# Layer 2's routed experts: tiles of 123 rows gathered by token number, the first weights loaded during the layer norm

## What was changed

An expert's block is now four tiles of 123 rows (492) in place of 512. The scatter of the tokens is gone: the layer norm's rows go to DRAM in token order during the norm, and each of an expert's four tiles is fetched by an indirect DMA of 128 rows that is given token numbers. Those numbers come from products of one-hot matrices: VectorE writes, for each tile of tokens, which of 123 rows (low) and which of 32 tiles (high) each token has, TensorE multiplies the two, and the shares are found by a second such product. The weights of experts 0 and 1 and the biases are requested during the layer norm, after the blanks of the output buffer; the blanks of the input buffer and one wait stage are gone. The weights w1 of later experts are requested when the products that read the old ones are done.

```diff
-        c.routed = (nc.dram_tensor("routed_in", (ROUTED + NP, D + 2), F32, kind="Internal").ap(),
+        c.routed = (nc.dram_tensor("routed_in", (NP, D), F32, kind="Internal").ap(),
...
-    room = -(-cap // P) * P
+    slot = -(-cap // rt)
...
+        w1 = s.sb("w1", [P, 2, KD, fh])
+        w2 = s.sb("w2", [P, 2, mh, D])
+        b1 = s.sb("b1", [P, ne, mh])
+        b2 = s.sb("b2", [P, 2, D])
...
-            layernorm(nc, "l2f_ln", c, x, xn[:, :, 0:D], xt, ahead=[
-                [(places_in[:, r:r + 8, :], blank[:]) for r in range(0, ne * room // P, 8)] +
-                [(tokens_out[:, r:r + 5, :], blank[:, 0:5, 0:D]) for r in range(0, T, 5)]])
+            layernorm(nc, "l2f_ln", c, x, xn, xt, ahead=[
+                [(tokens_out[:, r:r + G1, :], blank[:]) for r in range(0, T, G1)],
+                [(b1[:].rearrange("p e m -> p (e m)"), vec_cols(a[f + "b1"].rearrange("e n -> (e n)")))] +
+                [pair for e in range(2) for pair in (
+                    (w1[:, e], a[f + "w1"][e].rearrange("(k p) n -> p k n", p=P)),
+                    (w2[:, e], a[f + "w2"][e].rearrange("(k p) n -> p k n", p=P)),
+                    (b2[:, e], a[f + "b2"][e:e + 1, :].to_broadcast([P, D])))]],
+                kept=c.routed[0].rearrange("(p t) d -> p t d", p=P))
...
-            settle(nc, "l2f_settle", c, 0)
...
+                    link(dve.tensor_scalar(place[:], place[:], float(cap), -1.0, ALU.min, ALU.add))
+                    link(dve.tensor_scalar(whole[:], place[:], 1.0 / slot, None, ALU.mult))
+                    link(dve.scalar_tensor_tensor(out=low[:], in0=whole[:], scalar=-float(slot), in1=place[:], op0=ALU.mult,
+                                                  op1=ALU.add))
+                    link(dve.tensor_scalar(tmp[:], low[:], 0.0, None, ALU.is_lt))
+                    link(dve.scalar_tensor_tensor(out=low[:], in0=tmp[:], scalar=float(slot), in1=low[:], op0=ALU.mult,
+                                                  op1=ALU.add))
+                    link(dve.scalar_tensor_tensor(out=high[:], in0=tmp[:], scalar=-1.0, in1=whole[:], op0=ALU.mult, op1=ALU.add))
                     link(dve.tensor_tensor(one[:], one[:], over_mid(base[:], T), ALU.mult))
                     link(dve.tensor_reduce(tmp[:], one[:], AX, ALU.add))
-                    link(dve.scalar_tensor_tensor(out=place[:], in0=place[:], scalar=float(cap), in1=tmp[:],
-                                                  op0=ALU.min, op1=ALU.add))
-
-                    link(dve.tensor_tensor(place[:], place[:], behind[:], ALU.subtract))
-                    link(dve.tensor_tensor(place[:], place[:], kept[:], ALU.mult))
-                    link(dve.tensor_tensor(put[:], place[:], behind[:], ALU.add))
+                    link(dve.tensor_tensor(high[:], high[:], tmp[:], ALU.add))
+                    link(dve.scalar_tensor_tensor(out=low[:], in0=low[:], scalar=1.0, in1=kept[:], op0=ALU.add, op1=ALU.mult))
+                    link(dve.tensor_scalar(low[:], low[:], -1.0, None, ALU.add))
+                    dve.tensor_tensor(share[:], prob[:], kept[:], ALU.mult)
...
+                for e in range(2, ne):
+                    b = e % 2
+                    sp.wait_ge(hid_ps, (e - 1) * mh)
                     sp.dma_start(w1[:, b], a[f + "w1"][e].rearrange("(k p) n -> p k n", p=P)).then_inc(w_loaded[b], 16)
+                    sp.wait_ge(y_read, (e - 1) * rt)
...
-                for t in range(T):
-                    pool.indirect_dma_start(rows_in, bass.IndirectOffsetOnAxis(ap=put[:, t:t + 1], axis=0),
-                                            xn[:, t, :], None, bounds_check=ne * room + NP - 1, oob_is_err=True
-                                            ).then_inc(put_landed, 16)
-                pool.wait_ge(put_landed, 16 * T)
-                pool.sem_inc(put_done, 1)
...
+                def gather(e):
+                    if e >= 2:
+                        pool.wait_ge(turned, KD * (e - 1))
+                    for t in range(rt):
+                        pool.indirect_dma_start(rows[:, e % 2, t, :], None, tokens_in,
+                                                bass.IndirectOffsetOnAxis(ap=token[:, e * rt + t:e * rt + t + 1], axis=0),
+                                                bounds_check=NP - 1, oob_is_err=True).then_inc(rows_landed[e % 2], 16)
...
+                pool.wait_ge(c.loaded[0], c.n_loaded[0])
+                pool.wait_ge(tokens_set, 1)
+                for e in range(2):
+                    gather(e)
                 for e in range(ne):
+                    if e + 2 < ne:
+                        gather(e + 2)
...
+                def find(r, first, n):
+                    for g in range(T // G1):
+                        pe.wait_ge(marked, r * (T // G1) + g + 1)
+                        for t in range(g * G1, (g + 1) * G1):
+                            last = pe.matmul(py[0:slot, r, first * nh:(first + n) * nh], low_hot[:, t, :],
+                                             marks[:, t, first:first + n].rearrange("p v n -> p (v n)"), start=(t == 0),
+                                             stop=(t == T - 1), skip_group_check=True)
+                    last.then_inc(found_ps, 1)
...
+                find(0, 0, 2)
+                find(1, 2, 3)
+                pe.wait_ge(c.loaded[1], c.n_loaded[1])
                 turn_rows(0)
...
-                            last = pe.matmul(ph[:, m % 4, :], w1[:, b, k, m * P:(m + 1) * P], cols[:, b, k, :],
+                            last = pe.matmul(ph[:, m % 4, 0:room], w1[:, b, k, m * P:(m + 1) * P], cols[:, b, k, :],
...
+                link(dve.memset(found[:, 0:2], 0.0))
+                link(dve.memset(res[:], 0.0))
+                dve.wait_ge(lanes_set, 4)
+                for g in range(T // G1):
+                    ts = slice(g * G1, (g + 1) * G1)
+                    dve.tensor_tensor(low_hot[:, ts, :], over_last(low[:, ts], slot), over_mid(lane[:, 0:slot], G1), ALU.is_equal)
+                    link(dve.tensor_tensor(high_hot[:, ts, :], over_last(high[:, ts], nh), over_mid(lane[:, 0:nh], G1),
+                                           ALU.is_equal))
+                    dve.tensor_scalar(marks[:, ts, 0, :], high_hot[:, ts, :], lane_p[:, 0:1], None, ALU.mult)
+                    dve.tensor_tensor(marks[:, ts, 1, :], high_hot[:, ts, :], over_last(lane_t[:, ts], nh), ALU.mult
+                                      ).then_inc(marked, 1)
+                dve.wait_ge(found_ps, 1)
+                link(dve.tensor_copy(found[0:slot, 0:2].rearrange("p v n -> p (v n)"), py[0:slot, 0, 0:2 * nh]))
+                dve.sem_inc(found_read, 1)
+                link(dve.scalar_tensor_tensor(out=number[:], in0=found[:, 0, :], scalar=float(T), in1=found[:, 1, :],
+                                              op0=ALU.mult, op1=ALU.add))
+                link(dve.tensor_scalar(token[:], number[:], -1.0, 0.0, ALU.add, ALU.max))
+                dve.sem_inc(tokens_set, 1)
+                link(dve.tensor_scalar(nobody[:], found[:, 1, :], 0.5, NOBODY, ALU.is_lt, ALU.mult))
+                link(dve.scalar_tensor_tensor(out=home[:], in0=number[:], scalar=-1.0, in1=nobody[:], op0=ALU.add,
+                                              op1=ALU.add))
+                link(dve.tensor_copy(third[:, 0], share[:]))
+                link(dve.tensor_tensor(less[:], share[:], third[:, 0], ALU.subtract))
+                link(dve.tensor_copy(third[:, 1], less[:]))
+                link(dve.tensor_tensor(third[:, 2], less[:], third[:, 1], ALU.subtract))
+                for g in range(T // G1):
+                    ts = slice(g * G1, (g + 1) * G1)
+                    for k in range(3):
+                        last = dve.tensor_tensor(marks[:, ts, 2 + k, :], high_hot[:, ts, :], over_last(third[:, k, ts], nh), ALU.mult)
+                    last.then_inc(marked, 1)
...
```

More of the change, by code:

```diff
@@ L40 @@
 SLOPE = 0.2
-ROUTED = 8 * 512
 WHOLE = 4096.0
@@ L2347, in build @@
         c.res_landed = [top.cx.enter_context(nc.semaphore(f"res{i}_landed")) for i in range(HELD)]
-        c.put_landed = top.cx.enter_context(nc.semaphore("put_landed"))
+        c.rows_landed = [top.cx.enter_context(nc.semaphore(f"rows{b}_landed")) for b in range(2)]
         c.back_landed = [top.cx.enter_context(nc.semaphore(f"back{b}_landed")) for b in range(2)]
@@ L2778, in l2_ffn @@
 def l2_ffn(nc, c, a, x, tables, dinv, scatters):
-    ne, fh = 8, 1024
+    ne, fh, rt = 8, 1024, 4
     cap = -(-5 * N // (4 * ne))
-    room = -(-cap // P) * P
+    slot = -(-cap // rt)
+    mh = fh // P
     f = "L2_ffn_"
     with Scope(nc, "l2f") as s:
-        xn = s.sb("xn", [P, T, D + 2])
-        put = s.sb("put", [P, T], U32)
+        xn = s.sb("xn", [P, T, D])
+        low = s.sb("low", [P, T])
+        high = s.sb("high", [P, T])
+        share = s.sb("share", [P, T])
+        w1 = s.sb("w1", [P, 2, KD, fh])
+        w2 = s.sb("w2", [P, 2, mh, D])
+        b1 = s.sb("b1", [P, ne, mh])
+        b2 = s.sb("b2", [P, 2, D])
```

(135 more changed lines are left out.)

2 lines of the change are left out of this document (removed).

## The computation

```python
C = max(1, math.ceil(CAPACITY_FACTOR * T / E))          # 489
probs = jax.nn.softmax(x @ gate_w + gate_b, axis=-1)
idx = jnp.argmax(probs, axis=-1)
prb = jnp.take_along_axis(probs, idx[:, None], axis=1)[:, 0]
one_hot = jax.nn.one_hot(idx, E, dtype=jnp.float32)
pos = (jnp.cumsum(one_hot, axis=0) * one_hot).sum(-1).astype(jnp.int32) - 1
kept = pos < C
buf = jnp.zeros((E, C, D)).at[idx, pos_safe].set(x, mode='drop')
hmid = jax.nn.relu(jnp.einsum('ecd,edf->ecf', buf, w1) + b1[:, None, :])   # 256 -> 1024
ybuf = jnp.einsum('ecf,efd->ecd', hmid, w2) + b2[:, None, :]               # 1024 -> 256
y_tok = ybuf[idx, pos_g] * (prb * kept)[:, None]
y = jnp.nan_to_num(y_tok, nan=0.0, posinf=10000.0, neginf=-10000.0)
```

## Where the time went without the edit

| | before |
|---|---|
| time, median of 3 | 5644.97 us (5639.35 to 5649.9) |
| profiled execution: time, span | 5642.05 us, 5640.0 us |
| granted TensorE clock, mean | 0.886 |
| TensorE (PE) busy | 4343.9 us (77%) |
| VectorE (DVE) busy | 3237.3 us (57%) |
| ScalarE (ACT) busy | 2113.4 us (37%) |
| GpSimd (POOL) busy | 1227.8 us (22%) |
| DMA over the span | 720.20 MB, mean 128 GB/s |

### One profiled run, no edit

One profiled execution on the slowest core, in us unless ns is written; L12 is line 12 of the kernel. 1 busy time (PEld: TensorE's weight loads), 2 busy tenths in 40 slices (PEclk: granted clock), 3 DMA queues, 4 the chain that ended last, 5 costly groups with the idle time before them and its releaser, 6 DMA issues. The chain is left out here.

```text
span 5640.0 us, 59050 instructions
## 1 busy us (share of the span) xinstructions
PE 4343.9 (77%) x18690; PEld 2858.5 (51%) x18690; DVE 3237.3 (57%) x6093; ACT 2113.4 (37%) x4158; POOL 1227.8 (22%) x1488
## 2 busy tenths in 40 slices
PE   1448346996684989969998899899698397989777
PEld 1335234775111767757776222322577365757467
DVE  7867235113897559841213898897697345454433
ACT  0003113113784035522222788788555111020322
POOL 1566666660220001100000111210011110000055
PEclk9869678998787989979999899899899698999889
DMA  8205233116443655420001444443353334635077
GB/s 347 112 1 168 89 115 105 38 38 204 153 158 130 205 182 190 147 52 0 0 0 43 144 155 137 156 157 105 141 196 127 116 112 130 219 122 170 24 201 218
DMA packets 453233, 720.20 MB, mean 128 GB/s; under 512 B 113846, under 2 KB 255539, under 8 KB 446941
## 3 DMA queue, kind: packets, MB, share of 16 engines
q1 hardware_dynamic: 402124, 674.29, 36.2%
q0 software_dynamic: 31152, 22.08, 1.6%
q10 hardware_dynamic: 19680, 20.48, 1.2%
HBM read 587.11 MB, written 134.25 MB: 128 GB/s over the span
## 5 line engine op out<-in xcount | busy, mean ns | idle before, releaser
L1450 PE MATMUL l2g_a_agg_acc<-all_x,l2g_a_h 128*65 128x512 f32 (+1 forms) x1400 | 644.5, 585 | 23.8 <-ACT l2g_a_agg_flat L1475 21.1
L428 POOL DMA_INDIRECT table<-first_count,first_cell x416 | 448.1, 1077 | 395.1 <-DVE first_cell L376 148.8
L1547 DVE SCALAR_TENSOR_TENSOR all_x<-all_x,l2g_a_agg_counts 128x512 f32<-128x512 f32 (+1 forms) x700 | 404.7, 626 | 121.7 <-ACT all_x L1498 121.3
L1487 ACT ACTIVATE l2g_a_agg_z<-l2g_a_agg_z 128x512 f32<-128x512 f32 (+1 forms) x700 | 344.3, 538 | 141.2 <-PE l2g_a_agg_z L1430 115.9
L1498 ACT ACTIVATE all_x<-l2g_a_agg_z 128x512 f32<-128x512 f32 (+1 forms) x700 | 353.7, 569 | 0.1
L2030 DVE SCALAR_TENSOR_TENSOR all_x<-l1f_moe_py,l1f_gate,all_x 128x256 f32 x200 | 96.7, 484 | 437.3 <-PE l1f_moe_py L1987 437.3
L883 PE MATMUL l3g_agg_acc<-l3g_agg_halves,l3g_agg_exact 128*128 128x512 f32 x1250 | 304.1, 398 | 51.4 <-DVE l3g_agg_exact L936 46.5
L1450 PEld LDWEIGHTS l2g_a_agg_acc<-all_x,l2g_a_h 128*65 128x65 f32 x1400 | 169.7, 144 | 284.7 <-issue 206.6
L1681 PE MATMUL l1g_gat_agg_acc<-l1g_gat_h,l1g_gat_agg_p 128*128 128x257 f32 x1250 | 283.4, 386 | 21.1 <-DVE l1g_gat_agg_p L1768 14.2
L1681 PE MATMUL l2g_b_agg_acc<-l2g_b_h,l2g_b_agg_p 128*128 128x257 f32 x1250 | 284.0, 387 | 19.6 <-DVE l2g_b_agg_p L1768 12.8
L2014 ACT ACTIVATE l1f_moe_hid<-l1f_moe_ph,l1f_vec 128x640 f32<-128x640 f32 x160 | 141.4, 883 | 413.2 <-PE l1f_moe_ph L2001 413.2
(11 more groups left out here) (804 smaller groups left out, 9265.1 us busy)
## 6 DMA issues: line engine op xcount, KB each, us to landing
l3g_agg_counts<-table SPq DMA_DIRECT2D x250, 320.0 KB, 3.4
l2g_a_agg_counts<-table SPq DMA_DIRECT2D x300, 256.0 KB, 4.3
table<-counting_eye_rows SPq DMA_DIRECT2D x25, 1600.0 KB, 37.3
l0g_agg_counts<-table SPq DMA_DIRECT2D x125, 320.0 KB, 4.9
l1g_agg_counts<-table SPq DMA_DIRECT2D x125, 320.0 KB, 3.5
l2g_a_mask<-far SPq DMA_DIRECT2D x50, 800.0 KB, 4.4
l1g_gat_agg_counts<-table SPq DMA_DIRECT2D x150, 256.0 KB, 3.9
l2g_b_agg_counts<-table SPq DMA_DIRECT2D x150, 256.0 KB, 4.0
```

What stands on the lines that cost most here:

```text
L428: pool.indirect_dma_start(self.table, bass.IndirectOffsetOnAxis(ap=self.cell[:, b, p:p + 1], axis=0), self.count(b, p), None, bounds_check ...
L1450: pe.matmul(to, rhs(t, r * per + h), p[:, u % n_p, 0:n], start=(t == 0), stop=(t == nt - 1), skip_group_check=True).then_inc(summed, 1)
L1487: act.activation(z[:, u % nz, 0:n], z[:, u % nz, 0:n], ACT.Relu, scale=1.0 - SLOPE).then_inc(bent, 1)
L1547: dve.scalar_tensor_tensor(out=w, in0=w, scalar=1.0, in1=counts[:, b % n_counts, 0:n], op0=ALU.min, op1=ALU.mult).then_inc(weighted, 1)
```

## Timing with the edit

Change in run time: -0.28%.

The changed kernel took 5629.35 us (median of 12 runs, 5626.02 to 5632.31), the kernel before beside it 5645.3 us (12 runs, 5639.35 to 5650.28). The ratio is 0.9972 with a 95% interval of 0.9963 to 0.998: faster by 0.28%, or 16 us. The profiled execution took 5631.83 us with a span of 5630.1 us.

A forecast was written before the change was run, and what follows sets the result against it. TensorE was taken to wait 38.2 us behind 25 indirect writes at the experts' start, then to be bound by its own products. Terms: 17.5 + 4.4 - 6 = 16 us saved, giving 5629 us, range 5614 to 5642.

The forecast's parts named there:

- The new way to the first transpose: Start of the experts' stage: clearing, one-hots, products and four gathers take about 20.5 us instead of 38.2, saving 17.5 us.
- The second set of marks is free: Start of the experts' stage: the second set of marks runs beside the gathers; no time was counted for it.
- Narrower tiles save 4.4 us: Experts' products by w1: 492 columns in place of 512, 4% of 113.3 us, saves 4.4 us.
- Gathers for later experts hide in GpSimd's idle time: Experts' loop: later experts' gathers cost nothing, since GpSimd idled 213 us in that loop.
- The norm's stage ends 6 us later, because SyncE has more to hand over: Layer norm: 4.3 MB of weights and biases and 3.2 MB of rows queue behind the blanks, costing an estimated 6 us.
- The wait stage that goes pays for the longer arithmetic of places: Arithmetic of places: its extra length is paid for by the removed wait stage, so nothing enters the sum.
- The way to a slower kernel, SyncE held for 15 us: Norm ends 15 us later, one-hots and gathers take 30 us rather than 20: 5648 us.

## Afterwards

### Why the prediction held, and which of its terms were off

The forecast was 5629 us, 16 us faster than before; measured were 5629.35 us against 5645.3 us. The main cause is the one named: in the old kernel 25 indirect writes left GpSimd one every 1.28 us, and nothing of the experts' work could start until they had landed, so that the first transpose came 38.21 us after the start of the experts' stage. In the changed kernel it comes after 22.27 us, 15.94 us less. With 25 such writes put back into the changed kernel, to a buffer that nothing reads, that stretch grew by 23.2 us to 45.47 us and the time by 24.2 us to 5653.57 us, so what stands in GpSimd's queue there is on the path one for one.

- *The new way to the first transpose.* Forecast: 20.5 us, saving 17.5 (its terms add to 20.4, and 38.2 less that is 17.8; the slip is small). Measured: 22.27 us, saving 15.94. Finding the token numbers took 12.7 us against 12.5 forecast, but misses cancel in it. The five groups of one-hots took 7.6 us rather than 9: the 615-column one-hot took 0.80 us as estimated, but a group followed the last after 1.5 us, not 1.8. Against that, VectorE began its clearing 0.7 us into the stage, and product, copy and small operations took 2.6 us from the last group to the first gather, not 1.5. The clearing itself took 1.76 us ahead of the one-hots; it writes a buffer that only the results use, and putting it elsewhere was not tried. The mis-sized term is the gathers: from the first gather's start to the first transpose 9.55 us, not 7.9. The four gathers held GpSimd for 6.3 us rather than 5.1, one of them 2.03 us where the others took 1.01 to 1.21, and from their end to the transpose it was 3.3 us rather than 2.8.
- *The second set of marks is free.* Its products ran from 4468.95 to 4472.5 us, while the gathered rows came at 4477, so TensorE and VectorE did not wait for it. Whether it is quite free is not shown: the gather of 2.03 us began while VectorE wrote these marks (last section).
- *Narrower tiles save 4.4 us.* The period of an expert fell from 28.59 to 28.04 us, 0.55 us for each of eight experts, which is 4.4 us; with 128 rows put back it was 28.59 us again. Over the whole stretch only 3.57 us are seen. In the changed kernel TensorE needed longer to leave the low clock at the start of the first expert, as the windows below show: the first 32 products by w1 took 16.50 us where the wider ones before had taken 16.04.
- *Gathers for later experts hide in GpSimd's idle time.* They did: TensorE waited 0.8 us in all before the products by w1, as before, and GpSimd still idled 168.8 us before its result writes.
- *The norm's stage ends 6 us later, because SyncE has more to hand over.* Mechanism right, the size and its split wrong: the 6 us were not worked out from rows. The stage was 3.05 us longer, and the router product behind it 1.69 us, which was not in the sum. With the weights requested late again both went away (21.22 and 19.52 us against 20.72 and 20.10 before), and the whole took 5621.75 us.
- *The wait stage that goes pays for the longer arithmetic of places.* Nearly: -0.34 and +0.72 us.

By stretches the sum is 3.05 + 1.69 - 0.34 + 0.72 - 15.94 - 3.57 = -14.39 us, against -16 forecast. The misses partly offset one another: the first transpose gained 1.6 us less than forecast and the narrow tiles 0.8 us less, the places cost 0.4 us more, and the norm and the router together lost 1.3 us less. The medians fell by 1.6 us more than the stretches, in code that the change leaves alone, and that a time of 5629.35 us met a forecast of 5629 so closely is in part luck. The way to a slower kernel, SyncE held for 15 us, did not occur here. In the old kernel with only the early request added, the stage ended 10.7 us later: there 7.3 MB of blanks stood ahead of the weights in place of 3.2 MB and held SyncE for the first 15.0 us of the norm, not 4.2, and the requests behind them took about 16 us in both kernels.

Of the parts of the change that were run, then, the gathers brought the gain, the tile width added about 4 us, and the early weights took 5.8 us away (4.8 in the norm and the router; the rest goes with the clock in the first expert, whose first 32 products by w1 took 15.21 us with the weights late and 16.50 in the changed kernel). The first product by w1 could not start before rows were there, and the weights had landed by then in either order. That the blanks of the input buffer go was not run alone; with the weights late again the norm took 21.22 us against 20.72, so no gain of theirs is seen, though the rows' own writes are added there.

Windows of TensorE (us, PE busy, PEclk, DMA share, GB/s), two after the start of the router product and two after the first product by w1. Kernel before:

```profile
4408.70:4412.70 4.00, 3.97 (x28) 0.78 0.02 4
4412.70:4416.70 4.00, 4.00 (x21) 0.50 0.00 0
4488.60:4492.60 4.00, 3.94 (x5) 0.50 0.00 0
4492.60:4496.60 4.00, 4.00 (x10) 0.97 0.00 0
```

Kernel after:

```profile
4414.00:4418.00 4.00, 4.00 (x21) 0.54 1.09 382
4418.00:4422.00 4.00, 4.00 (x20) 0.50 1.03 421
4479.80:4483.80 4.00, 3.98 (x5) 0.50 0.34 99
4483.80:4487.80 4.00, 4.00 (x8) 0.73 0.22 66
```

Changed kernel with the weights requested late:

```profile
4412.90:4416.90 4.00, 4.00 (x31) 0.85 0.05 14
4416.90:4420.90 4.00, 4.00 (x21) 0.50 0.00 0
4477.00:4481.00 4.00, 4.00 (x6) 0.56 0.24 71
4481.00:4485.00 4.00, 4.00 (x12) 1.00 0.22 66
```

The router product starts on what is left of the full clock (2.4 GHz) that the norm's transposes had won. In the kernel before, where TensorE had been idle 1.18 us, it ran the first 2 us at 1.00 and fell to 0.50 in the third, 0.78 as the mean of four. After 3.77 us of idleness the mean is 0.54, and from the second microsecond on it is 0.50, the low level of 1.2 GHz. So the 3 us of waiting for SyncE cost another 1.7 us of clock. A longer wait costs little more: after 4.41 us and after 11.89 us of idleness the stretch of the router took 22.04 and 22.05 us, against 21.79 after 3.77 us. In the first expert's products the clock rose within the first 4 us in one kernel and after about 6 us in another, and that is the remainder of the third point: 32 products of 492 columns at the pace of the kernel before would be an estimated 15.4 us (16.04 x 492/512), and they took 16.50, 1.1 us more, where 0.8 us were missing. The Trainium skill, "TensorE: Matmul & The Clock Gate", section "What's actually happening", says that the throttled state is the default and that activity releases it; the traces agree, with 0.50 in the first window of products by w1 and 0.97 in the second in the kernel before.

The Trainium skill, "DMA: Bandwidth & Descriptors", section "Rules for kernel authors", advises to issue a DMA early and to wait on its semaphore late so that it overlaps with compute. Here the measurement decides against it for these loads: issued early they cost 4.8 us in the norm and the router, because the stage ends only when SyncE has handed everything over, and issued late they were hidden anyway.

### What to carry to other kernels

Indirect DMAs are priced one by one on GpSimd's queue, 1.28 us for each write of 128 rows here and about 1.3 us for each gather (1.01 busy, 0.30 between); whether the price changes with the number or length of the rows was not tried. Where a scatter of everything stands ahead of the first consumer, finding the source numbers and gathering only the first consumer's rows shortens the start, even if it takes 12.7 us of small vector work. A load moved "early" is free only if the engine that issues it is not the last one into the next meeting of the engines; look at which engine releases the next stage, and at whether the load was ever waited for.

### What the runs showed of the hardware

- How long a request held SyncE differed with what stood just ahead of it. The same load of w1 (1 MB) held SyncE for 0.38 us in the middle of the experts' loop, and for 4.82 us right behind the 32 KB of biases that go out by columns. In the norm two such loads behind those biases took 7.99 us with 7.3 MB of blanks ahead of all of it and 7.66 us with 3.2 MB, so the amount of blanks hardly mattered for them.
- Loads of 4384 KB requested in the 12.7 us before the first gather slowed the first expert's four gathers by little: the first transpose came 22.66 us after the stage's start against 22.27, though 336 to 364 GB/s were moving while they went out.
- In all four traces of kernels with the gathers one indirect DMA held GpSimd for 2.03 to 2.28 us where its neighbours took about 1 us. Each time it began 2.2 to 2.5 us after VectorE had begun writing the second set of bf16 marks. Whether VectorE's writes delay it was not tried.
